# A transformer stack on eight cores: the first attention's scores stay in PSUM until both exponentials have read them

## The chip, the cores and the metric

The kernel runs on the 8 cores of one Trainium2 chip, as one program without any exchange between the cores. The metric is the device time in microseconds (us) of the slowest core; the median of several runs counts. The engines of a core are TensorE (PE, matrix multiply, its weight loads shown apart as PEld), VectorE (DVE), ScalarE (ACT), GpSimd (POOL) and SyncE (SP, which issues all DMAs here). Each engine takes its instructions in order; semaphores join them.

## The reference

The input is 2 sequences of 1024 tokens with 128 features. Four blocks follow, each with a residual and a layer norm:

```
x = layernorm(x + attention0(x))    # 16 heads of 64, causal, no bias, scores * 64**-0.5
x = layernorm(x + int8 linear(x))
x = layernorm(x + attention1(x))    # 16 heads, causal, bias, a "ghost" term in the softmax sum
x = layernorm(x + gated ffn(x))     # ternary weights
```

Only attention0 matters here: q, k and v projections, `scores = q k^T * scale`, entries above the diagonal at minus infinity, softmax along the row, times v, and the output projection.

## The kernel before

Each group of four cores has one sequence. In the first attention every core computes the whole sequence; from the second attention on each core keeps two query tiles of 128 rows.

**The rounds.** The first attention (`first_heads`) takes 8 pairs of heads in 32 rounds (`ROUNDS`), four to a pair. Round n works on two query tiles of the pair, for both heads e = 0 and 1: a big one of 1024, 896, 768 or 640 keys (n % 4 = 0 to 3) and a little one of 128, 256, 384 or 512 keys, always 1152 keys together. Precision is kept by splitting: q and k are held as a high and a low fp32r part and a score tile is the sum of three products; the exponentials are split into an f16 high part and an f16 low part.

**One round** goes through the engines like this:
- PE (`scores`, matmuls L806): 12 or 6 matmuls make a score tile of both heads, the big one in the two-bank tensors `big0` and `big1`, the little one in `small0` and `small1`. Before them PE waits until the tile of round n-1 in these banks was read.
- DVE (`negate`, L1121): one combined instruction reads the scores from PSUM, adds the causal mask (`mask`, bf16, 1024 columns), scales by -SCALE, writes the result to `p_job` in SBUF and gives the row's minimum in `neg_max`; a short instruction reads the accumulator out. It counts `neg_done`, which frees the bank.
- ACT (`exp1`): for the big tile of each head an exponential of `p_job` to f16 in `hl_job` (L992), then the fp32 exponential in place in `p_job` (L994); for the little tiles the fp32 one only. It counts `exp_done`.
- DVE (step `hi`, L1256) makes the little tiles' high parts; POOL (L609) the low parts, exponential minus high part, counted in `lo_pool`.
- SP (L525): two DMA transposes of high and low parts from `hl_job` to `pT_job`, one for each head.
- PE (`values`, L813 to L815): three rounds later (`LAG`), the weighted sums with v in `av0` and `av1`; DVE normalises them (L1149, L1150).

**Items.** Between these steps PE makes the next pair's operands: transposed weights (`qkw`, L654), k halves, q halves and v tiles (L648 to L650), one or two in a round: qkw beside the 1024-key tile, two k halves beside 896, two q halves beside 768, two v tiles beside 640 keys (pairs 0 to 3 only). They go through the banks of `small0` and `small1` (`HEAD_RING`). ACT evacuates an item's high part (L908), DVE subtracts it from PSUM for the low part (L1036, v: L1074). In a round the order on PE is: big scores, items, weighted sums of one head, little scores, weighted sums of the other head. On ACT: the items' evacuations, four big exponentials, two little ones. On DVE: minimum of head 0, the items' low parts, minimum of head 1, the high parts of round n-1, the two little minima, the normalisation. In rounds 0 to 2 further v tiles go through the `av` banks.

All engines follow one list of steps (`PLAN`) written out by hand; each engine's queue is this order with the steps of other engines left out.

The lines that the change touches:

```
pe.wait_ge(neg_done, count_of(n - 1, size, e))      # scores: the bank is free
nc.vector.tensor_tensor_reduce(out=p_of(n, e)[:, columns], in0=(big, small)[size][e][:, 0:keys],
                               in1=mask[:, S - keys:S], scale=-SCALE, scalar=-MASKED, op0=ALU.add,
                               op1=ALU.min, accum_out=neg_max[:, e, m:m + 1]).then_inc(neg_done, 1)
nc.scalar.activation(place, place, ACT.Exp, scale=-1.0, bias=bias).then_inc(exp_done, 1)
```

Of the kernel before, what the change touches and what calls it, by code (L numbers as in the profile page):

```python
# [30 lines left out]
BF16 = mybir.dt.bfloat16  # L31
# [43 lines left out]
def tile_of(n, size):  # L75

    return 7 - n % 4 if size == BIG else n % 4
# [8 lines left out]
def count_of(n, size, e):  # L86

    return 4 * n + 2 * size + e + 1
# [146 lines left out]
def layers_kernel(nc, a, out):  # L235
    with ExitStack() as ctx:
        def sb(name, shape, dt=F32, stack=ctx):
            return stack.enter_context(nc.sbuf_tensor(name, shape, dt))
# [96 lines left out]
        att = ExitStack()  # L335
        gap = sb("gap", [P, 512], F32, att)
        v_all = sb("v_all", [P, H, TB, VW], F16, att)
        mask = sb("mask", [P, S], BF16, att)
        tri = sb("tri", [P, P], F32, att)
        slot_mask = sb("slot_mask", [P, 3 * BANK], BF16, att)  # L340
        bv_bc = sb("bv_bc", [P, E], F32, att)
# [88 lines left out]
        def p_of(n, e):  # L430

            return p_job[:, 2 * e + n % 2, :]
# [21 lines left out]
            return (slice(0, D), slice(D, P)) if h % 2 == 0 else (slice(D, P), slice(0, D))  # L454


        MASKS = 7
        CONSTS = 11


        @block.sync
# [96 lines left out]
        def _(pool):  # L558
            made_here = [0]

            def ordered(ins):

                made_here[0] += 1
                ins.then_inc(consts, 1)
                pool.wait_ge(consts, made_here[0])
# [5 lines left out]
            ordered(nc.gpsimd.memset(tri[:, :], 0.0))  # L571
            ordered(nc.gpsimd.affine_select(out=tri[:, :], in_=tri[:, :], compare_op=ALU.is_ge, fill=MASKED,
                                            base=0, pattern=[[-1, P]], channel_multiplier=1))
            ordered(nc.gpsimd.memset(mask[:, 0:S - P], 0.0))
            ordered(nc.gpsimd.tensor_copy(mask[:, S - P:S], tri[:, :]))
            def largest(layer):

                pool.wait_ge(tops_ready, layer + 1)
# [56 lines left out]
        def _(pe):  # L635
# [21 lines left out]
            def item(kind, w, who, ring):  # L657
# [4 lines left out]
                bank = c.place[(kind,) + w]  # L662
                if bank in (4, 5) and scored[bank - 4]:

                    pe.wait_ge(neg_done, scored[bank - 4])
                if kind == "xT":
                    layer, j = w
                    if layer == 0:
# [117 lines left out]
            def scores(n, size):  # L786

                p, m = n // 4, tile_of(n, size)
                side, keys = p % 2, (m + 1) * P
                if n % 4 == 0 and size == BIG:  # L790
                    after("q", p, 1)
                if n == 0 and size == BIG:
                    pe.wait_ge(consts, MASKS)
                for e in range(2):
                    if n:

                        pe.wait_ge(neg_done, count_of(n - 1, size, e))
                    free(*((2 * e, 2 * e + 1) if size == BIG else (4 + e,)))
                    if size == LITTLE:
                        scored[e] = count_of(n, size, e)  # L800
                for wq, wk, first, final in ((q_hi, k_lo, True, False), (q_lo, k_hi, False, False), (q_hi, k_hi, False, True)):
                    for lo in range(0, keys, BANK):
                        cols = max(min(BANK, keys - lo), 2 * P)
                        for e in range(2):
                            r = slice(e * D, (e + 1) * D)
                            last = mm((big, small)[size][e][:, lo:lo + cols], wq[side][r, m * P:(m + 1) * P],  # L806
                                      wk[side][r, lo:lo + cols], start=first, stop=final)
                            if final and lo + BANK >= keys:
                                last.then_inc(mx_done, 1)

            def weighted(out, ph, pl, v, start, stop):

# [63 lines left out]
            for step in PLAN:  # L876
                if step[0] in ("item", "now"):
                    item(*step[1:])
                elif step[0] == "s1":
                    scores(*step[1:])  # L880
                elif step[0] == "av":
                    values(*step[1:])
                elif step[0] == "s2":
                    second_scores(*step[1:])
                elif step[0] == "av2":
                    second_values(*step[1:])
                elif step == ("heads", 1):

                    pe.wait_ge(hi_done, c.hi)
                    pe.wait_ge(lo_done, c.lo)  # L890
                elif step == ("drain", 0):

                    pe.wait_ge(neg_done, FIRST_NEGS)
                elif step == ("heads_end", 0):

                    pe.wait_ge(norm_done, FIRST_GROUPS)
                elif step == ("heads_end", 1):
                    pe.wait_ge(neg_done, FIRST_NEGS + 2 * H)
                    pe.wait_ge(norm_done, FIRST_GROUPS + H)
# [3 lines left out]
        def _(act):  # L903
# [3 lines left out]
            def evacuate(dst, src, func=copy, **kw):  # L907
                nc.scalar.activation(dst, src, func, **kw).then_inc(hi_done, 1)  # L908

            def item(kind, w, who, ring):  # L910
# [9 lines left out]
                    evacuate(qkT_hi[:, w[0] % 2, :], ps[:, 0:2 * P])  # L920
                elif kind in ("q", "k"):
                    p, half = w
                    evacuate((q_hi if kind == "q" else k_hi)[p % 2][:, half * BANK:(half + 1) * BANK], ps)
                elif kind == "a":
                    evacuate(a_all[:, joined_rows(w[0]), 0, :], ps.rearrange("p (h e) -> p h e", h=4))
                elif kind == "y":
# [52 lines left out]
            for step in PLAN:  # L979
                if step[0] in ("item", "now"):  # L980
                    item(*step[1:])
                elif step[0] == "exp1":
                    _, n, size = step
                    m, columns = tile_of(n, size), columns_of(n, size)
                    for e in range(2):
                        place, bias = p_of(n, e)[:, columns], neg_max[:, e, m:m + 1]
                        act.wait_ge(neg_done, count_of(n, size, e))
                        if size == BIG:
                            if n >= 3:

                                act.wait_ge(turned_of(n, e), 16 * (n // 3))
                            nc.scalar.activation(hl_of(n, e)[:, columns], place, ACT.Exp, scale=-1.0,  # L992
                                                 bias=bias).then_inc(hi_act, 1)
                        nc.scalar.activation(place, place, ACT.Exp, scale=-1.0, bias=bias).then_inc(exp_done, 1)  # L994
                elif step[0] == "exp2":
                    _, h, m = step

# [23 lines left out]
        def _(dve):  # L1021
# [13 lines left out]
            def rest(dst, ps, hi):  # L1035
                tt(dst, ps, raw(hi), ALU.subtract).then_inc(lo_done, 1)  # L1036

            def item(kind, w, who, ring, ps):
# [11 lines left out]
                    rest(xsT_lo[:, :], ps[:, 0:NQ], xsT_hi[:, :])  # L1050
                elif kind == "qkw":
                    rest(qkT_lo[:, w[0] % 2, :], ps[:, 0:2 * P], qkT_hi[:, w[0] % 2, :])
                elif kind in ("q", "k"):
                    p, half = w
                    r = slice(half * BANK, (half + 1) * BANK)
                    rest((q_lo if kind == "q" else k_lo)[p % 2][:, r], ps, (q_hi if kind == "q" else k_hi)[p % 2][:, r])
                elif kind == "a":
                    r = joined_rows(w[0])
                    rest(a_all[:, r, 1, :], ps.rearrange("p (h e) -> p h e", h=4), a_all[:, r, 0, :])
# [50 lines left out]

            def negate(n, size, e):

                m, columns = tile_of(n, size), columns_of(n, size)
                keys = (m + 1) * P
                if n == 0:
                    dve.wait_ge(consts, MASKS)
                dve.wait_ge(mx_done, count_of(n, size, e))
                if n >= 2:

                    dve.wait_ge(lo_pool, count_of(n - 2, LITTLE, e))  # L1120
                nc.vector.tensor_tensor_reduce(out=p_of(n, e)[:, columns], in0=(big, small)[size][e][:, 0:keys],  # L1121
                                               in1=mask[:, S - keys:S], scale=-SCALE, scalar=-MASKED, op0=ALU.add,
                                               op1=ALU.min, accum_out=neg_max[:, e, m:m + 1]).then_inc(neg_done, 1)

            def second_negate(h, m):

# [241 lines left out]
```

## Time and profile before

| what | us |
|---|---|
| time before, median of 3 runs (lowest, highest) | 435.37 (434.82, 437.65) |
| profiled execution: its own time | 437.41 |
| its span, slowest core (core 7; the cores from 428.6) | 435.6 |
| busy in the span: PE / DVE / ACT / POOL | 335.8 / 297.4 / 284.8 / 224.0 |
| first big minimum to last big minimum of the first attention begins at | 17.5 to 212.9 |

The page shows one execution on the slowest core. Its first part gives each engine's busy time, its second the span in 40 slices with the TensorE clock granted in each, its fourth the chain of work that ended last. The times of the first attention are best read from the timeline of one engine over a stretch: start, length, line, what is written from what, and in brackets the idle time ahead and who ended it. A line ending in x2 or x3 is that many like instructions merged, and its length is that of all of them. Matmuls are pipelined, so the length of a merged line reaches from the first start to the last modelled end. An instruction of ACT or DVE may be shown to start a little before the former one ends. A stretch may lack some matmul records.

### The profile page before, as it was taken

Reading aid. Unit: us, or ns where it says so; the run is one execution under the profiler, and the core shown is the slowest. Engines: PE = TensorE matmul, PEld = TensorE weight load, DVE = VectorE, ACT = ScalarE, POOL = GpSimd, SP = SyncE. Lnnn points to the kernel's source line nnn. Section 1 sums busy time; section 2 is a strip of 40 time slices with the busy share of each in tenths; the row PEclk is TensorE's granted clock in tenths of the full one; section 3 lists DMA queues with packets and bytes.
Section 4 is the critical chain, followed back from the end, with each engine's and each line's share of the span. In section 5 each row is a group of like instructions: output and inputs, shape, how many; then the busy total and the mean of one; then the engine's idle time right before and its main releaser. Section 6 shows DMA issues by size and latency. Waiting matters only on the chain.

```text
span 435.6 us, 10388 instructions; the slowest of 8 cores (428.6 to 435.6 us)
## 1 busy us (share of the span) xinstructions
PE 335.8 (77%) x3833; PEld 270.3 (62%) x3833; DVE 297.4 (68%) x786; ACT 284.8 (65%) x416; POOL 224.0 (51%) x187
## 2 busy tenths in 40 slices
PE   3677888878889879897549991175999999769583
PEld 2455666656667666676449991154776667568583
DVE  1687799958788978897715657855677777626542
ACT  2579699968989999997722143337677778516332
POOL 3018687874988987999930302004366667620000
PEclk9988899989999999998958995559899999858898
DMA  6424799999999999999998010082488878930000
GB/s 159 78 63 108 122 194 202 181 205 214 166 217 179 187 218 230 220 219 201 214 232 163 2 50 0 1 255 61 97 148 151 149 138 175 184 79 0 2 0 12
DMA packets 214385, 59.62 MB, mean 137 GB/s; under 512 B 203712, under 2 KB 212800, under 8 KB 214336
## 3 DMA queue, kind: packets, MB, share of 16 engines
q1 hardware_dynamic: 214336, 58.96, 72.7%
q8 instruction: 31, 0.51, 0.6%
q14 instruction: 18, 0.15, 0.1%
HBM read 8.48 MB, written 0.13 MB: 20 GB/s over the span
## 4 chain that ended last, share of the span: by engine, by line
PE 31%; DVE 19%; ACT 19%; DMA 13%; issue 10%; POOL 7%; DVEq 0%; SPq 0%; POOLq 0%; ACTq 0%
DMA pT_job<-hl_job 10%; POOL hl_job L609 5%; PE big L806 5%; ACT p_job L994 4%; ACT hl_two L1003 3%; ACT probs L1004 3%; ACT hl_job L992 3%; PE big L654 3%; DVE p_job L1121 3%; PE small L736 3%; ACT v_all L908 3%; DVE probs L1135 2%; DMA pT_two<-hl_two 2%; PE big L736 2%; PE small L648 2%
## 5 line engine op out<-in xcount | busy, mean ns | idle before, releaser
L609 POOL TENSOR_TENSOR hl_job<-p_job,hl_job 128x128 f16<-128x128 f32 (+7 forms) x128 | 160.4, 1288 | 40.1 <-DVE hl_job L1256 20.8
L994 ACT ACTIVATE p_job<-p_job,neg_max 128x128 f32<-128x128 f32 (+7 forms) x128 | 92.0, 763 | 0.8 <-DVE neg_max L1121 0.8
L622 POOL TENSOR_TENSOR hl_two<-probs,hl_two 128x1024 f16<-128x1024 f32 (+1 forms) x32 | 52.6, 1653 | 62.6 <-ACT probs L1004 30.9
L813 PE MATMUL av<-v_all,pT_job 128*128 128x65 f16 x576 | 61.6, 196 | 17.7 <-DMA pT_job<-hl_job 17.7
L813 PEld LDWEIGHTS av<-v_all,pT_job 128*128 128x128 f16 x576 | 53.8, 98 | 30.9 <-issue 28.8
L1121 DVE CUSTOM_DVE_ANT_0 p_job<-big,mask 128x1024 f32<-128x1024 f32 (+3 forms) x64 | 64.7, 1018 | 11.7 <-PE big L806 11.1
L992 ACT ACTIVATE hl_job<-p_job,neg_max 128x1024 f16<-128x1024 f32 (+3 forms) x64 | 62.9, 983 | 13.1 <-DMA pT_job<-hl_job 6.8
L814 PE MATMUL av<-v_all,pT_job 128*128 128x64 f16 x576 | 61.4, 197 | 0.0
L815 PE MATMUL av<-v_all,pT_job 128*128 128x65 f16 x576 | 61.2, 195 | 0.0
L815 PEld LDWEIGHTS av<-v_all,pT_job 128*128 128x128 f16 x576 | 54.5, 101 | 0.0
L814 PEld LDWEIGHTS av<-v_all,pT_job 128*128 128x128 f16 x576 | 54.3, 99 | 0.2
L1074 DVE SCALAR_TENSOR_TENSOR v_all<-av,v_scale,v_all 128x512 f16<-128x512 f32 x24 | 17.6, 749 | 23.8 <-ACT v_all L908 23.8
L1004 ACT ACTIVATE probs<-probs,neg_max 128x1024 f32<-128x1024 f32 (+1 forms) x32 | 29.1, 923 | 0.0
L1121 DVE CUSTOM_DVE_ANT_0 p_job<-small,mask 128x128 f32<-128x128 f32 (+3 forms) x64 | 28.6, 483 | 0.4 <-PE small L806 0.4
L806 PE MATMUL small<-k_lo,q_hi 64*128 64x256 f32 (+2 forms) x64 | 13.7, 413 | 18.8 <-DVE k_lo L1036 5.9
L813 PE MATMUL av<-v_all,pT_two 128*128 128x65 f16 x192 | 23.3, 204 | 6.3 <-DMA pT_two<-hl_two 4.3
L1256 DVE TENSOR_REDUCE hl_job<-p_job 128x128 f16<-128x128 f32 (+3 forms) x64 | 28.0, 478 | 0.0
L813 PEld LDWEIGHTS av<-v_all,pT_two 128*128 128x128 f16 x192 | 18.8, 103 | 12.1 <-issue 8.1
L1003 ACT ACTIVATE hl_two<-probs,neg_max 128x1024 f16<-128x1024 f32 x16 | 18.4, 1149 | 9.6 <-DVE neg_max L1135 5.3
L1135 DVE CUSTOM_DVE_ANT_0 probs<-big,slot_mask 128x1024 f32<-128x1024 f32 x16 | 19.5, 1218 | 6.6 <-PE big L650 6.6
L806 PE MATMUL big<-k_lo,q_hi 64*128 64x512 f32 (+2 forms) x128 | 22.2, 426 | 1.6 <-DVE q_lo L1036 1.6
L814 PE MATMUL av<-v_all,pT_two 128*128 128x64 f16 x192 | 23.1, 204 | 0.0
(321 smaller groups left out, 885.0 us busy)
## 6 DMA issues: line engine op xcount, KB each, us to landing
h_nat<-in_L_ffn_h_w SPq DMA_DIRECT2D x2, 1024.0 KB, 9.9
pT_job<-hl_job SPq DMA_TRANSPOSE x64, 5.0
w_qk<-in_L_attn_Wqkv_w SPq DMA_DIRECT2D x2, 512.0 KB, 8.4
w_nat<-in_L_ffn_w_w SPq DMA_DIRECT2D x3, 256.0 KB, 5.9
x_tok<-in_x SPq DMA_DIRECT2D x2, 256.0 KB, 3.9
w_qk<-in_L_attn_wq SPq DMA_DIRECT2D x8, 64.0 KB, 3.2
w_qk<-in_L_attn_wk SPq DMA_DIRECT2D x8, 64.0 KB, 4.0
w_vo<-in_L_attn_wv SPq DMA_DIRECT2D x1, 512.0 KB, 6.5
```

The source lines that it names most:

```text
L609: nc.gpsimd.tensor_tensor(hl_of(n, e)[:, WIDTH + columns.start:WIDTH + columns.stop], p_of(n, e)[:, columns], hl_of(n, e)[:, columns], ALU ...
L622: nc.gpsimd.tensor_tensor(part_of(h, m, 1), probs[:, h % 2, SLOT_KEYS[m]], part_of(h, m, 0), ALU.subtract).then_inc(pl_done, 1)
L806: last = mm((big, small)[size][e][:, lo:lo + cols], wq[side][r, m * P:(m + 1) * P], wk[side][r, lo:lo + cols], start=first, stop=final)
L813: mm(out, ph, v[:, 0:D + 1], start=start, stop=False)
L814: mm(out[:, 0:D], ph, v[:, D + 2:VW], start=False, stop=False)
L815: return mm(out, pl, v[:, 0:D + 1], start=False, stop=stop)
L992: nc.scalar.activation(hl_of(n, e)[:, columns], place, ACT.Exp, scale=-1.0, bias=bias).then_inc(hi_act, 1)
L994: nc.scalar.activation(place, place, ACT.Exp, scale=-1.0, bias=bias).then_inc(exp_done, 1)
L1003: nc.scalar.activation(part_of(h, 0, 0), place, ACT.Exp, scale=-1.0, bias=bias).then_inc(ph_act, 1)
L1004: nc.scalar.activation(place, place, ACT.Exp, scale=-1.0, bias=bias).then_inc(exp_done, 1)
L1121: nc.vector.tensor_tensor_reduce(out=p_of(n, e)[:, columns], in0=(big, small)[size][e][:, 0:keys], in1=mask[:, S - keys:S], scale=-SCALE, ...
L1135: nc.vector.tensor_tensor_reduce(out=probs[:, h % 2, SLOT_KEYS[m]], in0=(big, small)[m][h % 2][:, :], in1=masked, scale=-SCALE, scalar=-MA ...
```

## The change

The score tile is no longer copied to SBUF. q is scaled by -SCALE when it is evacuated, so PSUM holds the negated scaled scores; PE adds the mask with one more bf16 matmul for each tile and head (identity times a 128x128 mask of +1e30 above the diagonal, on the diagonal block alone); DVE takes the row's minimum with a plain reduction and writes nothing else; ACT reads the scores from PSUM for both exponentials and writes to `hl_job` and `p_job`. What frees the banks is now `exp_done` in place of `neg_done`: for the next round's scores, for the items in the little banks, and at the end of the rounds. The wait for `lo_pool` of round n-2, which guards `p_job`, moves from DVE to ACT. The mask shrinks from 1024 to 128 columns.

```diff
-        mask = sb("mask", [P, S], BF16, att)
+        mask = sb("mask", [P, P], BF16, att)
...
-            ordered(nc.gpsimd.memset(mask[:, 0:S - P], 0.0))
-            ordered(nc.gpsimd.tensor_copy(mask[:, S - P:S], tri[:, :]))
+            ordered(nc.gpsimd.tensor_scalar(mask[:, :], tri[:, :], -1.0, None, ALU.mult))
...
                 if bank in (4, 5) and scored[bank - 4]:
-                    pe.wait_ge(neg_done, scored[bank - 4])
+                    pe.wait_ge(exp_done, scored[bank - 4])
...
                     if n:
-                        pe.wait_ge(neg_done, count_of(n - 1, size, e))
+                        pe.wait_ge(exp_done, count_of(n - 1, size, e))
...
-                            last = mm((big, small)[size][e][:, lo:lo + cols], wq[side][r, m * P:(m + 1) * P],
-                                      wk[side][r, lo:lo + cols], start=first, stop=final)
-                            if final and lo + BANK >= keys:
-                                last.then_inc(mx_done, 1)
+                            mm((big, small)[size][e][:, lo:lo + cols], wq[side][r, m * P:(m + 1) * P],
+                                      wk[side][r, lo:lo + cols], start=first, stop=final and lo + BANK < keys)
+                for e in range(2):
+                    mm((big, small)[size][e][:, m * P:keys], ident_bf[:, :], mask[:, :], start=False,
+                       stop=True).then_inc(mx_done, 1)
...
                 elif step == ("drain", 0):
-                    pe.wait_ge(neg_done, FIRST_NEGS)
+                    pe.wait_ge(exp_done, FIRST_NEGS)
...
-                    evacuate((q_hi if kind == "q" else k_hi)[p % 2][:, half * BANK:(half + 1) * BANK], ps)
+                    evacuate((q_hi if kind == "q" else k_hi)[p % 2][:, half * BANK:(half + 1) * BANK], ps,
+                             scale=-SCALE if kind == "q" else 1.0)
...
-                        place, bias = p_of(n, e)[:, columns], neg_max[:, e, m:m + 1]
+                        place, bias = (big, small)[size][e][:, 0:(m + 1) * P], neg_max[:, e, m:m + 1]
...
-                        nc.scalar.activation(place, place, ACT.Exp, scale=-1.0, bias=bias).then_inc(exp_done, 1)
+                        if n >= 2:
+                            act.wait_ge(lo_pool, count_of(n - 2, LITTLE, e))
+                        nc.scalar.activation(p_of(n, e)[:, columns], place, ACT.Exp, scale=-1.0, bias=bias).then_inc(exp_done, 1)
...
+                    stt(out=q_lo[p % 2][:, r], in0=ps, scalar=-SCALE, in1=raw(q_hi[p % 2][:, r]), op0=ALU.mult,
+                        op1=ALU.subtract).then_inc(lo_done, 1)
...
-                if n >= 2:
-                    dve.wait_ge(lo_pool, count_of(n - 2, LITTLE, e))
-                nc.vector.tensor_tensor_reduce(out=p_of(n, e)[:, columns], in0=(big, small)[size][e][:, 0:keys],
-                                               in1=mask[:, S - keys:S], scale=-SCALE, scalar=-MASKED, op0=ALU.add,
-                                               op1=ALU.min, accum_out=neg_max[:, e, m:m + 1]).then_inc(neg_done, 1)
+                nc.vector.tensor_reduce(neg_max[:, e, m:m + 1], (big, small)[size][e][:, 0:(m + 1) * P], AX.X,
+                                        ALU.min).then_inc(neg_done, 1)
```

## Rows read from the trace of the kernel before

**Rows 1.** Busy time by stretch: start:end, length, each engine's busy us, clock, DMA

```profile
127.40:149.70 22.30, 19.60 (x310) 15.50 (x308) 19.99 (x57) 20.79 (x31) 20.25 (x17) 1.00 1.06 201
```

**Rows 2.** Timeline of ACT, rounds 16 to 19: start us, length, line, what

```profile
132.08 1.13 ACT L992 ACTIVATE hl_job<-p_job,neg_max 128x1024 f16<-128x1024 f32 x1
133.12 1.72 ACT L994 ACTIVATE p_job<-p_job,neg_max 128x1024 f32<-128x1024 f32 x3
134.74 1.05 ACT L908 ACTIVATE k_hi<-small 128x512 fp32r<-128x512 f32 x2
135.70 1.03 ACT L992 ACTIVATE hl_job<-p_job,neg_max 128x896 f16<-128x896 f32 x1
136.63 1.04 ACT L994 ACTIVATE p_job<-p_job,neg_max 128x896 f32<-128x896 f32 x1
...
140.59 1.29 ACT L908 ACTIVATE q_hi<-small 128x512 fp32r<-128x512 f32 x2
141.78 0.93 ACT L992 ACTIVATE hl_job<-p_job,neg_max 128x768 f16<-128x768 f32 x1
...
147.44 0.81 ACT L994 ACTIVATE p_job<-p_job,neg_max 128x640 f32<-128x640 f32 x1
```

**Rows 3.** Timeline of PE, scores and items of rounds 16, 17 and 19

```profile
127.01 0.74 PE L806 MATMUL big<-k_lo,q_hi 64*128 64x512 f32 x4
128.05 0.63 PE L806 MATMUL big<-k_hi,q_hi 64*128 64x512 f32 x4
...
130.74 0.31 PE L806 MATMUL small<-k_hi,q_hi 64*128 64x256 f32 x2
...
131.91 0.67 PE L806 MATMUL big<-k_lo,q_hi 64*128 64x512 f32 x4
132.82 0.57 PE L806 MATMUL big<-k_hi,q_hi 64*128 64x512 f32 x4
...
134.58 0.39 PE L650 MATMUL small<-xT_hi,qkT_hi 128*128 128x512 f32 x1
...
144.47 0.62 PE L806 MATMUL big<-k_lo,q_hi 64*128 64x512 f32 x4
145.28 0.52 PE L806 MATMUL big<-k_hi,q_hi 64*128 64x512 f32 x4
```

**Rows 4.** Timeline of DVE in round 17

```profile
135.42 1.29 DVE L1036 TENSOR_TENSOR k_lo<-small,k_hi 128x512 fp32r<-128x512 f32 x2 [0.83 <-ACT k_hi L908]
```

**Rows 5.** Groups by shape: line, engine, operation, shapes, count, busy us, mean ns, idle

```profile
L908 ACT ACTIVATE y_hi<-av,y_bias 128x256 fp32r<-128x256 f32 x15 | 7.1, 474 | 17.3 <-PE av L650 17.3
L994 ACT ACTIVATE p_job<-p_job,neg_max 128x256 f32<-128x256 f32 x14 | 6.3, 495 | 0.0
L1121 DVE CUSTOM_DVE_ANT_0 p_job<-big,mask 128x1024 f32<-128x1024 f32 x14 | 17.0, 1220 | 1.8 <-PE big L806 1.8
L1203 DVE TENSOR_REDUCE tops<-x_tok 128x1 f32<-128x1024 f32 x1 | 1.2, 1212 | 0.0
L744 PE MATMUL big<-ident_bf,xq_bf 128*128 128x128 bf16 x8 | 1.2, 301 | 8.8 <-DVE xq_bf L1288 8.8
```

**Rows 6.** Timeline of ACT: the last big exponentials of rounds 4 and 31

```profile
57.01 1.43 ACT L994 ACTIVATE p_job<-p_job,neg_max 128x1024 f32<-128x1024 f32 x2
...
218.87 2.04 ACT L994 ACTIVATE p_job<-p_job,neg_max 128x640 f32<-128x640 f32 x3
```

**Rows 7.** Timeline of POOL: low parts of rounds 14 and 15

```profile
126.43 4.53 POOL L609 TENSOR_TENSOR hl_job<-p_job,hl_job 128x384 f16<-128x384 f32 x4 [1.71 <-DVE hl_job L1256]
```

**Rows 8.** Timeline of SP: loads of the second attention's weights

```profile
212.45 4.96 SPq L466 DMA_DIRECT2D w_qk<-in_L_attn_Wqkv_w  x2
```

**Rows 9.** Busy time by stretch around a fall of the clock, columns as in rows 1

```profile
90.00:94.60 4.60, 1.72 (x38) 1.33 (x35) 3.06 (x9) 2.07 (x3) 3.73 (x4) 1.00 1.21 124
94.60:98.00 3.40, 3.40 (x28) 2.58 (x25) 1.12 (x3) 2.14 (x4) 1.88 (x2) 0.50 1.11 252
```

**Rows 10.** Chain of waits: start us, length, what; the big scores in that fall

```profile
95.23 2.22 PE big L806 x10
```

More of the change, by code:

```diff
@@ L454, in half_of @@
             return (slice(0, D), slice(D, P)) if h % 2 == 0 else (slice(D, P), slice(0, D))
-        MASKS = 7
-        CONSTS = 11
+        MASKS = 6
+        CONSTS = 10
         @block.sync
@@ L1052, in item @@
                     rest(qkT_lo[:, w[0] % 2, :], ps[:, 0:2 * P], qkT_hi[:, w[0] % 2, :])
-                elif kind in ("q", "k"):
+                elif kind == "q":
                     p, half = w
                     r = slice(half * BANK, (half + 1) * BANK)
-                    rest((q_lo if kind == "q" else k_lo)[p % 2][:, r], ps, (q_hi if kind == "q" else k_hi)[p % 2][:, r])
+                    stt(out=q_lo[p % 2][:, r], in0=ps, scalar=-SCALE, in1=raw(q_hi[p % 2][:, r]), op0=ALU.mult,
+                        op1=ALU.subtract).then_inc(lo_done, 1)
+                elif kind == "k":
+                    p, half = w
+                    r = slice(half * BANK, (half + 1) * BANK)
+                    rest(k_lo[p % 2][:, r], ps, k_hi[p % 2][:, r])
                 elif kind == "a":
@@ L1111, in negate @@
             def negate(n, size, e):
[L1113 to L1116, printed above, removed]
+                m = tile_of(n, size)
                 dve.wait_ge(mx_done, count_of(n, size, e))
-                if n >= 2:
-                    dve.wait_ge(lo_pool, count_of(n - 2, LITTLE, e))
-                nc.vector.tensor_tensor_reduce(out=p_of(n, e)[:, columns], in0=(big, small)[size][e][:, 0:keys],
-                                               in1=mask[:, S - keys:S], scale=-SCALE, scalar=-MASKED, op0=ALU.add,
-                                               op1=ALU.min, accum_out=neg_max[:, e, m:m + 1]).then_inc(neg_done, 1)
+                nc.vector.tensor_reduce(neg_max[:, e, m:m + 1], (big, small)[size][e][:, 0:(m + 1) * P], AX.X,
+                                        ALU.min).then_inc(neg_done, 1)
             def second_negate(h, m):
```

## The prediction

> **What bounds the kernel now.** I read the busy table by stage first, then ScalarE's timeline in the first attention, then those of TensorE and VectorE beside it. The change touches only the first attention, rounds 0 to 31, some 200 us of the span. In a steady stretch of it ScalarE is busy 20.79 of 22.30 us, VectorE 19.99, TensorE 19.60, POOL 20.25, at the full granted clock (2.4 GHz) [rows 1]. The four are close to each other, so a round lasts as long as ScalarE's work only while nobody makes ScalarE wait. Its timeline shows that almost nobody does: last big exponential of round 16 from 133.12, little ones, k evacuations at 134.74, big exponentials of round 17 at 135.70, and so on [rows 2]. That works because TensorE is ahead. The big scores of round 17 begin at 131.91 and are done at 132.82 + 0.57 = 133.39 [rows 3], while the last big exponential of round 16 runs until 133.12 + 1.13 = 134.25 [rows 2]. Scores and exponentials overlap because the bank is free as soon as VectorE has copied it to p_job. After the change the bank is free only when ScalarE has read it twice.
>
> **The new wait.** TensorE may begin the big scores of round n when the second head's last big exponential of round n-1 has ended. In round 17 that is 134.25 in place of 131.91: 2.34 us late. Behind this wait stand, on TensorE's in-order queue, the scores themselves, the mask, the round's q, k or v items, and the weighted sums; behind the items stand ScalarE's evacuations, which come ahead of the exponentials in its own queue. So the round becomes one closed chain: exponential, scores, mask, items, evacuations, four big exponentials.
>
> Its links, each from a row. A hop from engine to engine is taken as 0.1 us with 0.05 from TensorE to ScalarE (the second big scores end at 133.39 and the k item's evacuation and its remainder on VectorE follow each other at about such distances: 134.74 to 135.42 is 0.58 of evacuation and 0.1 of hop) [rows 2, 4].
> - Big scores: 1024 keys 127.01 to 128.68, 1.67; 896 keys 131.91 to 133.39, 1.48; 640 keys 144.47 to 145.80, 1.33; 768 keys issue the same columns as 640, 1.33 [rows 3].
> - Mask: one matmul of 128 bf16 columns for each head, not in the trace. Low end 0.05 in all, drained behind the scores; high end 2 x 0.301 = 0.60, the mean of the 128x128 bf16 matmuls at L744 [rows 5]. Since the twelve score matmuls overlap so that they take 1.48 together, I take 0.15.
> - Two items after them: done at 134.58 + 0.39 = 134.97, 1.58 after the scores [rows 3]. The second one's evacuation then holds ScalarE (1.05 for two) 0.48 for k and (1.29 for two) 0.60 for q or v before the next instruction starts [rows 2].
> - Four big exponentials: an instruction starts about 0.1 before the former ends (135.70 with 1.03 long, next at 136.63) [rows 2]. So 896 keys: 3 x 0.94 + 1.04 = 3.86; 1024: 3 x 1.04 + 1.13 = 4.25; 768: 3 x 0.83 + 0.93 = 3.42; 640: 3 x 0.72 + 0.81 = 2.97.
> - The minimum of the second head comes on VectorE after the remainders of both items (from 135.42, 1.29 long) [rows 4], as now; in rounds with short exponentials that adds 0.2 (768 keys) and 0.35 (640 keys, with v items).
>
> Rounds, from the end of one last big exponential to the next: 896 keys with k: 0.1 + 1.48 + 0.15 + 1.58 + 0.05 + 0.48 + 3.86 = 7.7. 768 with q: 0.1 + 1.33 + 0.15 + 1.58 + 0.05 + 0.60 + 3.42, less 0.1 for hidden hops, and 0.2 = 7.3. 640 with v: 0.1 + 1.33 + 0.15 + 1.58 + 0.05 + 0.60 + 2.97 = 6.8, and 0.35 = 7.1. 1024: the minimum (1.220 now, [rows 5]) takes the items' place: 0.1 + 1.67 + 0.15 + 1.22 + 0.1 + 4.25 = 7.5. 640 without items (pairs 4 to 7): 0.1 + 1.33 + 0.15 + 0.82 + 0.1 + 2.97 = 5.5. The last pair has one light item in two rounds: 6.9 and 6.3.
>
> Rounds 5 to 31, 27 of them: 6 x 7.5 + 6 x 7.7 + 6 x 7.3 + 3 x 7.1 + 4 x 5.5 + 6.9 + 6.3 = 191.5. Now they take from 57.01 + 1.13 = 58.14 to 218.87 + 0.81 = 219.68, 161.5 [rows 6], transposes that came late included, which longer rounds hide. **Plus 30.0.**
>
> **The other edits.**
> - Exponentials out of PSUM: an evacuation with a bias operand, 256 elements from PSUM, takes 474 ns, the exponential of 256 elements from SBUF 495 [rows 5]. 21 ns on four of them in each chain, 27 rounds: minus 2.3 (ends 0 and minus 5). The Trainium skill (VectorE: DVE Perf Modes, its section on the TRN2 errata) gives ScalarE 52 cycles at 1.2 GHz less from PSUM than from SBUF, 43 ns; by it the term would be minus 4.7 and the forecast 2.4 lower; the trace's two rows show half of that.
> - Minimum by a plain reduction: 1024 elements take 1.212 us from SBUF (L1203), the combined instruction takes 1.220 from PSUM [rows 5]. Zero on the path; ends minus 2 and plus 2.
> - The wait on POOL's lows of round n-2 goes from VectorE to ScalarE. Behind it stand all later exponentials. Cover: POOL's run with the lows of round 14 ends at 126.43 + 4.53 = 130.96 at the latest, the exponential that would wait for it starts at 132.08 - 1.04 = 131.04 [rows 2, 7]; longer rounds widen that. Zero; without that cover up to 1 us a round.
> - q's remainder becomes a three-operand instruction on VectorE, the scaling of q is free in its evacuation; the little scores wait for their exponentials, which ScalarE runs while TensorE does the big scores; POOL builds a smaller mask long before round 0. Zero each; hidden by the items' evacuations and the chain.
> - Ramp, rounds 0 to 4: the v items already make TensorE late there; plus 1 (ends 0 and 2). No DMA is added or moved past another; the transposes come later with their rounds.
> - Tail: the last transposes queue behind the next layer's weight loads, which take SP 4.96 us to issue [rows 8], and still will: the backlog ahead of them goes. Minus 1 (ends minus 5 and 0).
>
> **The clock.** In rounds of 1024 keys TensorE will be through with its work (scores and mask until 1.92 after the last exponential, two weighted sums of about 0.86 each, as between 131.05 and 131.91 [rows 3], the little scores after the qkT remainder) at about 5.2 of 7.5 us and stand idle for 2.4; in the others for 1.1 to 1.5 at the end. In the trace the clock fell once in mid-stage to half (1.2 GHz): TensorE had been busy 1.72 of 4.60 us, then came 3.40 us at 0.50 [rows 9], and the big scores, 1.33 before, took 2.22 [rows 10]. With the items behind them such a fall costs about 1.4 us in the chain (scores 0.9 and a part of the items' 1.58). The rounds of 1024 keys come near to that idling, so I take about one fall in four rounds: 27 / 4 x 1.4 = **plus 9**. Ends: none, 0; one in every round, plus 38.
>
> **Sum**: 30.0 - 2.3 + 1 - 1 + 9 = 36.7. The profiled execution took 437.41 us around a span of 435.6, 2.0 above the median of the runs (435.37), inside their scatter. It would go to 474; against the median I predict 472.
>
> **Rivals.**
> 1. The chain at the full clock: TensorE's idling is never long enough. For it: in most rounds only 1.1 to 1.5 us stand free in one piece. Against it: 2.4 in every fourth. 435.4 + 27.7 = 463, own range 455 to 467.
> 2. Half clock in nearly every round, as idle TensorE and slow scores feed each other: 435.4 + 27.7 + 38 = 501. Against it: at half clock TensorE is busy throughout, and in the trace the fall was over after 3.40 us [rows 9].
> 3. Faster: ScalarE stays the bound, and its six exponentials a round get shorter: 6 x 21 ns x 31 rounds = 3.9 us, 431.5; VectorE and POOL also lose a write and its reading. The point from which it decides: the last big exponential has to end before TensorE reaches the next big scores. Round 17 misses that by 2.34 us, and only the first rounds, held up by v items, keep it. By the 43 ns of the Trainium skill's page (VectorE: DVE Perf Modes, the same section) it would be 427.4.
>
> **How the numbers follow.** Forecast 0.55 (own range 462 to 483), rival 1 0.23, rival 2 0.15, rival 3 0.07. The range 455 to 494 holds the forecast, rival 1 and the lower edge of rival 2, about 0.8. About 1% (4.4 us) is what a measurement can tell from no change: rival 3 lies across that line, so faster 0.05, same 0.02, slower 0.93.
>
> **What would show it.** In the new profile: big scores waiting for the exponential in nearly each round from 5 on, idle ahead of them 1 to 2.5 us; ScalarE idle ahead of the first evacuation of each round, some 1.5 us; first to last big exponential about 190 us and more for rounds 5 to 31; minima of 1024 keys near 1.2 us with no read of the accumulator after them; exponentials from PSUM some 20 to 40 ns shorter; mask pairs adding under 0.3 us to the scores; a handful of falls of the clock between 60 and 240 us; nothing changed in the second attention. Wrong it would be if the scores of round n start without that wait, or if the rounds keep near 6 us.

## The result and the profile after

The changed kernel takes 478.45 us (median of four executions, three of them 477.89 to 478.56), the kernel before 435.73 us: a ratio of 1.097, 95% interval 1.0922 to 1.1018, **42.7 us slower**. The medians count every execution, but the ratios, here and below, leave out those in which one die's granted clock was lower than the other's (the fourth one here, of 494.68 us, and one each in e3, e6 and e7). The forecast was 472 with a range of 455 to 494.

The profiled execution took 478.34 us, its slowest core (core 4) has a span of 476.4. From the page of the changed kernel (busy time by engine, share of the span, number of instructions; the chain that ended last, by engine; three of the costliest groups with count, busy us, mean ns of one, and the idle time just before them with what ended most of it):

```profile
span 476.4 us, 10451 instructions; the slowest of 8 cores (470.3 to 476.4 us)
PE 351.8 (74%) x3961; PEld 285.7 (60%) x3961; DVE 296.6 (62%) x658; ACT 279.7 (59%) x416; POOL 223.1 (47%) x186
...
PE 37%; ACT 21%; DVE 20%; issue 14%; DMA 4%; POOL 3%; SPq 0%; DVEq 0%; POOLq 0%; ACTq 0%
...
L994 ACT ACTIVATE hl_job<-big,neg_max 128x1024 f16<-128x1024 f32 (+3 forms) x64 | 60.9, 952 | 14.3 <-DVE neg_max L1125 13.4
...
L999 ACT ACTIVATE p_job<-big,neg_max 128x1024 f32<-128x1024 f32 (+3 forms) x64 | 61.1, 954 | 0.0
L805 PE MATMUL big<-k_lo,q_hi 64*128 64x512 f32 (+2 forms) x128 | 24.1, 451 | 41.3 <-ACT p_job L999 39.7
```

VectorE and ScalarE are busy for about as long as before (297 and 285 us then), so for these two the longer span is idle time, and in the chain that ended last ScalarE has 21% now, 19% before. The last row is the reading that matters: in front of the first of the big scores TensorE stood idle for 41.3 us, and 39.7 of these ended when an exponential into p_job ended (L999). The groups of L994 and L999 are the exponentials that now read the big scores out of PSUM.

The waits of core 4 between 60 and 255 us show the closed chain link by link (engine, tile and line, what was waited for: us in total, times, longest):

```profile
DVE neg_max L1125 <- PE big L809: 51.3, 26, 3.6
...
PE big L805 <- ACT p_job L999: 34.7, 26, 3.1
...
ACT k_hi L909 <- PE small L649: 21.3, 7, 3.6
...
ACT hl_job L994 <- DVE neg_max L1125: 11.6, 13, 2.1
ACT q_hi L909 <- PE small L649: 10.5, 6, 1.7
```

All 26 big scores that begin in this stretch (rounds 5 to 30) wait for the exponential, 1.3 us on average (34.7 / 26). ScalarE in turn waits for the items behind those scores (k 21.3, q 10.5) and, in rounds of 1024 and of 640 keys, for the minimum (11.6). TensorE waits for ScalarE, ScalarE for TensorE: that is the chain of the prediction.

In the timeline of ScalarE (start us, length, line, what; in brackets the idle time before) it looks like this; the first rows are rounds 13 and 14, of 896 and 768 keys (the kernel before has such rounds, 17 and 18, in [rows 2]), the last two the ends of rounds 4 and 31, where it had [rows 6]:

```profile
129.47 1.28 ACT L909 ACTIVATE k_hi<-small 128x512 fp32r<-128x512 f32 x2 [3.47 <-PE small L649]
130.65 1.00 ACT L994 ACTIVATE hl_job<-big,neg_max 128x896 f16<-128x896 f32 x1
131.53 1.01 ACT L999 ACTIVATE p_job<-big,neg_max 128x896 f32<-128x896 f32 x1
...
133.48 1.00 ACT L999 ACTIVATE p_job<-big,neg_max 128x896 f32<-128x896 f32 x1
134.37 0.84 ACT L999 ACTIVATE p_job<-small,neg_max 128x256 f32<-128x256 f32 x2
136.94 1.28 ACT L909 ACTIVATE q_hi<-small 128x512 fp32r<-128x512 f32 x2 [1.74 <-PE small L649]
138.12 0.89 ACT L994 ACTIVATE hl_job<-big,neg_max 128x768 f16<-128x768 f32 x1
...
62.74 1.12 ACT L999 ACTIVATE p_job<-big,neg_max 128x1024 f32<-128x1024 f32 x1
...
260.04 0.81 ACT L999 ACTIVATE p_job<-big,neg_max 128x640 f32<-128x640 f32 x1
```

ScalarE has nothing to do for 3.47 us ahead of the evacuations of round 13, whose scores and items ran at the half clock from 125.3 us on, and for 1.74 us in round 14; in [rows 2] such evacuations followed the little exponentials at once. TensorE, same stretch, with the fall of the clock at 94.5 us (round 9) and round 2 of the ramp ahead of it:

```profile
37.60 1.01 PE L805 MATMUL big<-k_lo,q_hi 64*128 64x512 f32 x4 [1.75 <-ACT p_job L999]
...
39.83 0.40 PE L809 MATMUL big<-mask,ident_bf 128*128 128x128 bf16 x2
...
94.57 1.11 PE L805 MATMUL big<-k_lo,q_hi 64*128 64x512 f32 x4 [2.17 <-ACT p_job L999]
...
96.20 0.98 PE L805 MATMUL big<-k_hi,q_hi 64*128 64x512 f32 x4
...
134.62 0.61 PE L805 MATMUL big<-k_lo,q_hi 64*128 64x512 f32 x4 [1.31 <-ACT p_job L999]
...
135.39 0.54 PE L805 MATMUL big<-k_hi,q_hi 64*128 64x512 f32 x4
135.87 0.29 PE L809 MATMUL big<-mask,ident_bf 128*128 128x128 bf16 x2
...
137.21 0.39 PE L649 MATMUL small<-xT_hi,qkT_hi 128*128 128x512 f32 x1
```

The last big exponential of round 13 ends at 133.48 + 1.00 = 134.48, the scores of round 14 begin at 134.62, the second item ends at 137.21 + 0.39 = 137.60, its evacuation ends about 138.2, and the next big exponential starts at 138.12. Nothing of this overlaps the big exponentials of the round before any more. In the fall the big scores of a 896-key round take 96.20 + 0.98 - 94.57 = 2.61, where such scores took 1.48 at the full clock [rows 3].

Busy time by stretch (start:end, length, busy us of PE, PEld, DVE, ACT and POOL with their counts, granted clock, DMA share, GB/s); the stretches are half clock in the ramp, the time before the fall at 94.5 and the fall itself (compare [rows 9]), and rounds 16 to 19 from end to end (the same four rounds as [rows 1]):

```profile
36.50:43.30 6.80, 5.70 (x22) 4.49 (x23) 2.43 (x4) 3.23 (x7) 5.07 (x5) 0.50 0.79 174
90.00:94.50 4.50, 1.76 (x39) 1.44 (x35) 3.83 (x9) 4.20 (x5) 2.68 (x3) 1.00 1.29 163
94.50:97.90 3.40, 3.33 (x16) 2.58 (x17) 0.46 (x1) 0.45 (x2) 3.40 (x3) 0.51 0.82 156
148.60:177.60 29.00, 21.63 (x318) 17.37 (x318) 19.93 (x40) 20.20 (x30) 20.65 (x18) 0.94 0.78 164
```

The four rounds take 29.0 us where [rows 1] took 22.3, with VectorE, ScalarE and POOL busy for about as long (19.9, 20.2 and 20.7 after 20.0, 20.8 and 20.3) and TensorE for 21.6 after 19.6, with one fall among them. No engine became the bound; all four idle more.

**Where the time went.** Core 7 was the slowest before (span 435.6), core 4 is now (476.4). Up to the end of round 4: 58.1 before, 62.74 + 1.12 = 63.9 after, +5.7. Rounds 5 to 31: 161.5 before [rows 6], 260.04 + 0.81 - 63.86 = 197.0 after, +35.5. The rest: 215.9 and 215.6, -0.3. Up to rounding that is +40.8, the difference of the two spans.

A round is measured from the end of the second head's last big exponential to the same point of the next round. The lengths in all kernels that ran (median of rounds 5 to 31, the slowest core of each profile, us; falls are stretches at half clock that begin between 55 us and the end of round 31). The row "before" is that of the slowest core; rounds 5 to 31 took 152.1 to 156.7 on its other seven, and no fall stands in them on cores 0 to 3.

| kernel | 1024 keys | 896, k | 768, q | 640, v | 640, no item | rounds 5 to 31 | falls |
|---|---|---|---|---|---|---|---|
| before | 6.55 | 5.68 | 5.62 | 6.07 | 4.34 | 161.5 | 3 |
| after | 7.38 | 9.07 | 7.15 | 6.98 | 5.38 | 197.0 | 6 |
| e1_wait_big | 7.33 | 9.06 | 7.16 | 6.95 | 5.31 | 200.6 | 8 |
| e2_wait_little | 6.56 | 6.46 | 6.22 | 6.62 | 4.31 | 164.2 | 0 |
| e3_warm | 7.38 | 7.65 | 8.62 | 6.97 | 5.38 | 194.6 | 4 |
| e4_no_mask | 7.19 | 9.10 | 7.05 | 6.90 | 5.17 | 197.7 | 7 |
| e5_warm_all | 7.38 | 7.68 | 7.14 | 6.97 | 5.37 | 188.5 | 0 |
| e6_psum_little | 6.58 | 6.42 | 6.19 | 6.55 | 4.46 | 166.1 | 0 |
| e7_psum_big | 7.39 | 9.18 | 7.15 | 6.96 | 5.38 | 198.5 | 7 |
| e8_split | 7.42 | 6.53 | 6.23 | 6.45 | 4.95 | 170.9 | 0 |

### The profile page after: what moved, and what is told of

Its sections match the earlier page's. It is cut to its first block, busy times and chain, and to the rows that moved or that the text cites. A ratio compares the mean times of both kernels' runs of the same rounds, so it can differ in the third digit from the quotient of the medians.

```text
span 476.4 us, 10451 instructions; the slowest of 8 cores (470.3 to 476.4 us)
## 1 busy us (share of the span) xinstructions
PE 351.8 (74%) x3961; PEld 285.7 (60%) x3961; DVE 296.6 (62%) x658; ACT 279.7 (59%) x416; POOL 223.1 (47%) x186
## 4 chain that ended last, share of the span: by engine, by line
PE 37%; ACT 21%; DVE 20%; issue 14%; DMA 4%; POOL 3%; SPq 0%; DVEq 0%; POOLq 0%; ACTq 0%
PE big L805 11%; ACT p_job L999 7%; DVE neg_max L1125 6%; ACT hl_two L1008 3%; ACT probs L1009 3%; ACT hl_job L994 3%; PE small L647 3%; ACT v_all L909 3%; PE big L653 3%; PE small L735 2%; DVE probs L1138 2%; PE small L649 2%; PE small L648 2%; POOL hl_job L608 2%; DMA pT_two<-hl_two 2%
## 5 line engine op out<-in xcount | busy, mean ns | idle before, releaser
L1125 DVE TENSOR_REDUCE neg_max<-big 128x1 f32<-128x1024 f32 (+3 forms) x64 | 64.6, 1019 | 57.6 <-PE big L809 57.6
L994 ACT ACTIVATE hl_job<-big,neg_max 128x1024 f16<-128x1024 f32 (+3 forms) x64 | 60.9, 952 | 14.3 <-DVE neg_max L1125 13.4
L999 ACT ACTIVATE p_job<-big,neg_max 128x1024 f32<-128x1024 f32 (+3 forms) x64 | 61.1, 954 | 0.0
L805 PE MATMUL big<-k_lo,q_hi 64*128 64x512 f32 (+2 forms) x128 | 24.1, 451 | 41.3 <-ACT p_job L999 39.7
L805 PEld LDWEIGHTS big<-k_lo,q_hi 64*128 64x128 f32 x128 | 11.8, 210 | 46.1 <-ACT p_job L999 38.3
L999 ACT ACTIVATE p_job<-small,neg_max 128x128 f32<-128x128 f32 (+3 forms) x64 | 30.6, 540 | 0.7 <-DVE neg_max L1125 0.5
L1125 DVE TENSOR_REDUCE neg_max<-small 128x1 f32<-128x128 f32 (+3 forms) x64 | 28.1, 480 | 0.0
L909 ACT ACTIVATE k_hi<-small 128x512 fp32r<-128x512 f32 x15 | 9.0, 597 | 27.1 <-PE small L649 26.5
```

Of the source, the lines that this page charges most:

```text
L999: nc.scalar.activation(p_of(n, e)[:, columns], place, ACT.Exp, scale=-1.0, bias=bias).then_inc(exp_done, 1)
L1125: nc.vector.tensor_reduce(neg_max[:, e, m:m + 1], (big, small)[size][e][:, 0:(m + 1) * P], AX.X, ALU.min).then_inc(neg_done, 1)
```

## The experiments

The theory: the exponentials' hold on the big banks closes a chain, and that chain with its falls of the clock is the whole loss. The rivals: the mask, the little banks, or the exponentials themselves carry a part of it. Times are medians with the ratio to the kernel before, timed on the same chip.

### e1: the wait alone

The kernel before, its copy to p_job, its mask and its exponentials unchanged; only the big scores wait one step longer.

```
-    pe.wait_ge(neg_done, count_of(n - 1, size, e))
+    pe.wait_ge(exp_done if size == BIG else neg_done, count_of(n - 1, size, e))
```

> The kernel before with one line changed: the big scores of round n wait for the big exponentials of round n-1 instead of for the minimum; scores are still copied to SBUF, mask and minimum as before. Theory (the closed chain through the big bank is the loss): about 478, 470 to 486, rounds of 896 keys near 9 us and the others near 7.3 as in the changed kernel. Rival (the loss is in the other edits, mask on TensorE and exponentials from PSUM): 436 to 442.

Measured: 482.08 us, ratio 1.1028 (1.0967 to 1.1088). The waits of its slowest core, 60 to 255 us:

```profile
PE big L806 <- ACT p_job L994: 38.9, 26, 3.3
...
ACT k_hi L908 <- PE small L650: 22.3, 11, 3.8
```

Nothing reads the scores a second time here, and yet the rounds have the changed kernel's lengths within 0.07 us, and the two waits are about as large (34.7 and 21.3 there). The wait alone makes the loss. What the other edits do nearly cancels; we put it down to shorter exponentials against the mask, both measured below, and no run takes the two apart.

### e2: the little banks alone

The kernel before; little scores, and the items in the little banks, wait for the little exponentials.

```
-    pe.wait_ge(neg_done, scored[bank - 4])
+    pe.wait_ge(exp_done, scored[bank - 4])
...
-    pe.wait_ge(neg_done, count_of(n - 1, size, e))
+    pe.wait_ge(neg_done if size == BIG else exp_done, count_of(n - 1, size, e))
```

> The kernel before, but the little scores and the items in the little banks wait for the little exponentials instead of for the minima; the big bank as before. Theory: ScalarE does the little exponentials while TensorE does the next big scores, so little is lost: 436 to 442. Rival (the items' wait for the little bank closes a chain as well): 455 or more.

Measured: 444.39 us, ratio 1.0175 (1.0124 to 1.0225), some 8 us. Waits, 60 to 220 us:

```profile
PEld small L648 <- ACT p_job L994: 18.8, 15, 1.9
...
ACT k_hi L908 <- PE small L650: 5.4, 6, 1.1
ACT q_hi L908 <- PE small L650: 5.1, 6, 1.1
```

The items (L648) wait for the little exponential up to 1.9 us, and the rounds with items are 0.55 to 0.78 longer than before; rounds 5 to 31 take 164.2 to 165.3 on all eight cores, where the kernel before has 152.1 to 161.5. So this wait isn't free by itself, and the expectation was a little low. In the changed kernel it shows once, for 1.3 us in all: there the big scores have to be waited for first, and by then the little exponentials are done.

### e3 and e5: the price of the falls

The changed kernel with matmuls that do nothing useful (128 x 128, into a part of an output bank that no one reads), put ahead of the wait of the big scores, where TensorE would idle. In e3 30 of them, in the rounds of 896 keys only; in e5 in every round from 5 on, 4, 30, 18 or 10 of them in rounds of 1024, 896, 768 and 640 keys.

```
+    if size == BIG and n >= 5:                   # e3: and n % 4 == 1
+        pe.wait_ge(norm_done, n - LAG - 1)
+        for _ in range(WARM[n % 4]):             # e3: 30
+            mm(av_ps[(n - LAG) % 2][:, 3 * P:4 * P], ident_bf[:, :], ident_bf[:, :], start=True, stop=True)
```

> The changed kernel with 30 dummy matmuls of 128 columns on TensorE ahead of the wait for the big bank in each 896-key round from round 5 on (they write unused columns of an accumulator bank that nobody reads then); nothing else. Theory (in these rounds the clock falls because TensorE idles 2.2 us ahead of the scores, and scores and items at half clock cost 1.4 to 1.6 us): rounds of 896 keys go from 9.1 to 7.6 us, no falls of the clock between 60 and 240 us, 466 to 471. Rival (the 896-key round is long by its own chain, the clock does not matter): 477 to 480.

Measured: 475.69 us, ratio 1.0876 (1.0762 to 1.0991); the profiled execution took 473.68. The rounds of 896 keys went to 7.65 as expected, on every core. On the slowest core (core 4) the rounds of 768 keys that follow them went from 7.15 to 8.62: four falls stand there now, at the next idle time. The other seven cores kept only one or two falls each, all of them at the same place, where a round of 896 keys passes into one of 768, and their rounds 5 to 31 take 190.0 to 191.6. So most falls were filled away and some moved on; the time was outside the expectation.

> As the kernel with dummy matmuls in the 896-key rounds, but with 4, 30, 18 and 10 dummies ahead of the big scores of rounds of 1024, 896, 768 and 640 keys, each run shorter than the idle time there. Theory (what is left of the falls only moved to other rounds): no fall of the clock between 60 and 240 us, rounds of 7.4, 7.65, 7.15 and 7.0 or 5.4 us throughout, 460 to 468. Rival (keeping TensorE busy costs as much as the falls did): 474 or more.

Measured: 469.65 us, ratio 1.0772 (1.0702 to 1.0843). No fall between 55 us and the end of round 31 on any core, and rounds 5 to 31 take 188.4 to 188.7 on all eight. On core 4 the scores of round 9 begin at 92.3 us here; the same lengths of time before and after that point, where the changed kernel has the fall:

```profile
87.80:92.30 4.50, 3.41 (x68) 3.06 (x65) 3.79 (x9) 4.23 (x5) 2.69 (x3) 1.00 0.84 184
92.30:95.70 3.40, 3.36 (x32) 2.61 (x33) 1.25 (x2) 1.19 (x4) 3.40 (x3) 1.00 1.14 238
```

TensorE is busy for 3.41 of 4.50 us where it was 1.76, and the clock stays at its full level (2.4 GHz). The falls cost 197.0 - 188.5 = 8.5 us on the slowest cores (6.5 to 10.3 over the cores of the changed kernel), the chain without them is 188.5. The total came out 1.7 us above the expected band; the two slowest cores ran their later stages longer (217 and 219 us after round 31, the others 211 to 213), at a mean granted clock of 0.88 to 0.89 against 0.92 to 0.93.

### e4: without the mask matmuls

The two mask matmuls of each size and round are left out (and with them the mask).

> The changed kernel without the mask matmuls; the mask is left out, so rows attend to later keys of their own diagonal block. Theory: a mask pair adds 0.1 to 0.2 us to the chain of a round, so 3 to 6 us in all: 472 to 475. Rival (the full-width matmul between the half-width ones costs much more): 465 or less.

Measured: 478.21 us, ratio 1.0944 (1.0872 to 1.1016): no gain where 3 to 6 us were expected. The rounds got shorter, by 0.19 (1024 keys), 0.10 (768), 0.08 and 0.21 (640), which is 6 x 0.19 + 6 x 0.10 + 3 x 0.08 + 4 x 0.21 = 2.8 us; but seven falls stand in place of six, some of them 6.8 us long, and rounds 5 to 31 take 197.7 (195.1 to 199.7 on the eight cores, 195.0 to 198.8 in the changed kernel). Our reading is that TensorE with less to do idles more, and that the clock takes the gain back. All eight cores fit it: their falls last 27 to 38 us in all, 17 to 27 in the changed kernel, while rounds 5 to 31 take 197 on average in both. No run tests it alone.

### e6 and e7: either half of the change

Exponentials out of PSUM, mask by TensorE and plain minimum for the little tiles only (e6) or for the big ones only (e7); the other size as before, with the combined instruction and the copy.

```
+    pe.wait_ge(neg_done if size == BIG else exp_done, count_of(n - 1, size, e))     # e6
+    pe.wait_ge(exp_done if size == BIG else neg_done, count_of(n - 1, size, e))     # e7
```

> The changed kernel with the big tiles as before (combined instruction with mask, copy to SBUF, bank freed by the minimum) and only the little tiles kept in PSUM. Theory (the loss is the chain through the big bank; the little one costs only what the little wait alone cost, 8 us): 438 to 447, no falls of the clock in mid-stage. Rival (the mask matmul, the plain minimum or the exponentials from PSUM cost, whatever the bank): 455 or more.

Measured: 445.73 us, ratio 1.0222 (1.0154 to 1.029). The little half costs what its wait alone cost in e2 (444.39), with the same lengths of the rounds within 0.15.

> The changed kernel with the little tiles as before (combined instruction, copy to SBUF, little banks and items freed by the minimum) and only the big tiles kept in PSUM. Theory: the little wait is hidden behind the big one, so undoing it gives back next to nothing: 472 to 480. Rival (the two waits add up): 466 to 470.

Measured: 484.94 us, ratio 1.1108 (1.1028 to 1.1188). Every kind of round and rounds 5 to 31 (198.5) are the changed kernel's. The little half adds nothing to the big half, though it costs 10 us alone. That e7 is slower as a whole than the changed kernel comes, in its profile, from later stages on cores 2 and 3; core 2 and core 0 between 340 and 420 us:

```profile
340.00:420.00 80.00, 75.31 (x665) 60.42 (x666) 56.69 (x132) 56.36 (x75) 45.35 (x28) 0.80 0.73 128
340.00:420.00 80.00, 73.51 (x741) 55.09 (x739) 58.53 (x142) 57.74 (x76) 47.34 (x29) 0.98 0.78 145
```

Core 2 did 665 matmuls at a granted clock of 0.80, core 0 741 at 0.98. None of the edits touches this stage, so kernels are compared by rounds 5 to 31 where their totals differ by this.

### e8: can the chain be cut?

e7 with another order on TensorE: big scores of head 0, then the items, then big scores of head 1, each head with its own wait.

```
-    steps += [("s1", n, BIG)] + items + turn + values[0]
+    steps += [("s1", n, BIG, (0,))] + items + [("s1", n, BIG, (1,))] + turn + values[0]
```

> As the kernel with only the big tiles in PSUM, but TensorE makes the big scores of head 0 as soon as that head's exponentials have ended, then the items, then the big scores of head 1. The matmuls of the two heads no longer run side by side, some 0.8 us more of TensorE a round. Theory (the chain costs because scores, mask and items all come after the last exponential): most of the loss comes back, 440 to 455, and ScalarE's idle ahead of the evacuations shrinks to under 0.5 us. Rival (reading the scores from PSUM is itself the cost, or TensorE's lost side-by-side work weighs as much): 465 or more.

Measured: 454.03 us, ratio 1.0414 (1.0353 to 1.0476). 30.9 of the 49.3 us that e7 lost come back. Waits, 60 to 235 us:

```profile
DVE neg_max L1139 <- PE big L813: 26.9, 45, 0.9
...
ACT hl_job L998 <- DVE neg_max L1139: 14.0, 26, 1.9
...
ACT q_hi L913 <- PE small L650: 3.8, 6, 0.6
ACT k_hi L913 <- PE small L650: 3.8, 6, 0.7
```

ScalarE's wait ahead of the evacuations, 21.3 us for k, is down to 3.8, since the items run while head 1's exponentials still do, and no fall stands in rounds 5 to 31 on any core. The expectation had this wait below 0.5 us each; it is 0.6. The rounds of 1024 keys stayed at 7.42: only the light qkw item stands between the heads there, and head 0's scores, free to start earlier, still begin at 136.47, behind weighted sums of which the last starts at 136.35. This version is the best with the big scores held in PSUM, and is still slower than the kernel before; no other order was tried.

## Why the prediction was right, and where it was not

**The chain: right.** Its lengths were forecast at 7.5, 7.7, 7.3, 7.1 and 5.5 us. Without falls (e5) they are 7.38, 7.68, 7.14, 6.97 and 5.37; the stage 188.5 against 191.5 - 2.3 = 189.2. e1 shows that the wait alone makes them. The idle time of TensorE ahead of the scores was put at 1 to 2.5 us; on core 4, the last pair apart, it is about 2.2 ahead of 896 keys, 1.3 ahead of 768, 0.8 ahead of 640 and 0.2 to 1.1 ahead of 1024.

**The clock: right in number and price.** One fall in four rounds at 9 us was forecast; there are six in 27 rounds (at 63.8, 94.5, 125.3, 156.0, 186.7 and 214.0 on core 4), one in nearly every turn of four rounds, for 8.5 us. TensorE's free time in a 1024-key round was put at 2.4 us; 2.17 stand ahead of the scores at 94.57. One reading of the trace before was short: the clock fell not once but twice in mid-stage on core 7 (0.50 also from 200.4 to 203.8 us), and once more as the rounds end, at 217.5 us, so the 161.5 us of the sum had falls in it already. The sum over 27 rounds took 1.4 us for each fall; the rounds that carry one are 9.07 against 7.68, 1.39 more. What the prediction did not see is that a fall is not tied to the rounds of 1024 keys: as e3 shows, once that idle time is filled the next one can get the fall. Nor does the longest wait have to bring one: on core 4 the 3.10 us ahead of the scores of round 29, at 243.02 us, did not. The Trainium skill (TensorE: Matmul & The Clock Gate, its section on HAM oscillation) describes such a loop for a matmul kernel, in which a DMA wait that comes back in every turn lowers the clock in every turn; the trace agrees for nearly every turn, with a wait for the exponential, and a turn of four rounds.

**The ramp: the step that missed.** It was priced at +1 with ends 0 and 2, because late v items would cover the wait. Measured on the same core it is +5.2 on core 4 (58.6 to 63.9) and +2.0 on core 7 (58.1 to 60.1). The timeline of TensorE shows why: round 2's scores stand 1.75 us waiting for the exponential, and then run at the half clock (1.2 GHz; 0.50 for 6.80 us from 36.5 us on core 4, 0.51 for 3.40 on core 7). The v items didn't cover this round; round 2 takes 11.0 us on core 4 and 10.0 on core 7, from 7.3 before. e3 and e5 tell the two apart, as their ramp is the changed kernel's: on five of their cores no half clock falls into round 2, and it takes 8.4 us. So the wait costs 1.1 there, and the half clock 1.6 to 2.6 more. The prediction counted falls from round 5 on only; the kernel before has two in the ramp (at 22.9 and 40.0 us on core 7), the changed one three (22.7, 36.3 and 46.6; on core 4 22.9, 36.5 and 50.2), and what the wait does to them was left out of both ends. Between the slowest cores the three terms missed by +4.7 (5.7 for 1), -1.2 (35.5 for 36.7, falls and exponentials included) and +0.7 (-0.3 for -1), together and up to rounding the 4.1 us between the sum and the spans' +40.8.

**The choice of core.** The sum was made on core 7, whose rounds 5 to 31 took 161.5 us; the other seven took 152 to 157, with longer later stages (217.8 to 219.2 us against 215.9). On core 7 the change cost 471.9 - 435.6 = 36.3 us, as in the sum; on the others 39 to 46. So the sum was right for the core that it was made on, and the forecast is low for the most part because another core was the slowest afterwards (476.4 against 471.9). The slowest core of this profile had the most lateness to absorb, and the longer rounds did absorb it, as the prediction said: before, core 7's weighted sums waited 12.3 us for transposes between 58 and 220 us, core 0's 6.4; in the changed kernel core 4's wait for none between 60 and 255 us.

**The little wait: right in the sum, not as argued.** It was priced at zero, since ScalarE runs the little exponentials during the big scores. That holds because the big scores are late (e7: no difference); with the big scores early it costs some 8 us (e2).

**The small terms.** Exponentials by shape: 1024 elements 1114 ns where they took 1135, 896 elements 1005 for 1032; the little ones of 128 elements, 388 for 386, gained nothing. From the groups by shape of the kernel before (two rows) and of the changed kernel:

```profile
L994 ACT ACTIVATE p_job<-p_job,neg_max 128x1024 f32<-128x1024 f32 x14 | 15.9, 1135 | 0.0
L994 ACT ACTIVATE p_job<-p_job,neg_max 128x896 f32<-128x896 f32 x14 | 14.4, 1032 | 0.0
```

```profile
L999 ACT ACTIVATE p_job<-big,neg_max 128x1024 f32<-128x1024 f32 x14 | 15.6, 1114 | 0.0
L999 ACT ACTIVATE p_job<-big,neg_max 128x896 f32<-128x896 f32 x14 | 14.1, 1005 | 0.0
L1125 DVE TENSOR_REDUCE neg_max<-big 128x1 f32<-128x1024 f32 x13 | 15.8, 1219 | 7.0 <-PE big L809 7.0
L999 ACT ACTIVATE p_job<-small,neg_max 128x128 f32<-128x128 f32 x14 | 4.5, 388 | 0.0
L809 PE MATMUL big<-mask,ident_bf 128*128 128x128 bf16 x54 | 8.3, 239 | 0.0
```

That is 21 to 27 ns in the big tiles' rows here, and 28 to 33 in the exponentials that write hl_job (1142 to 1114, 1037 to 1004); 21 had been taken. The Trainium skill's figure (VectorE: DVE Perf Modes, its section on the TRN2 errata) of 52 cycles, 43 ns, isn't reached in any of them. The minimum takes 1219 ns by a plain reduction, 1220 by the combined instruction [rows 5]: zero, as forecast, but for the read of the accumulator, 83 ns, that followed the combined one. The mask was taken at 0.15 us a round; e4 has 0.08 to 0.21. The tail was forecast at -1; -0.3 between the slowest cores, -1.6 on core 7, -2.6 to -6.2 on the others, each against itself.

**The rivals.** The chain at full clock (463) is what e5 made by force, 469.65; its slowest core has the chain (+27.0, for 27.7 forecast), a ramp 3.5 longer (61.6 for 58.1) and a rest 3.2 longer (219.1 for 215.9). Half clock in nearly each round (501) didn't come: one round in four has it. Faster (431.5) is out: ScalarE was not left as the bound, it idles 3.47 and 1.74 us ahead of the evacuations shown above.

## What to carry to other kernels

A copy out of PSUM that looks like waste may be what lets two engines overlap: before taking it away, ask from when on the bank is free again, and walk the engines that then wait for each other round the whole loop; here shorter exponentials (4 in each round by some 28 ns, 27 rounds: 3.0 us) were bought with a chain 188.5 - 161.5 = 27 us longer on the slowest core, and some 35 longer on the cores without a fall before (152.1 to 153.8). If a bank must be held, put work that doesn't need it between the scores of the two heads (e8), and price TensorE's idle time twice, once as waiting and once for the clock that falls behind it, the ramp included. Make the sum on a typical core too, not only on the slowest one, whose lateness a longer loop absorbs.

## What the runs showed of the hardware

- The falls follow TensorE's idling here and could be filled away: with matmuls of no use in the gaps the stage ran at full clock throughout and was 8.5 us shorter (e5), though TensorE did more. Filling one gap in four left one or two falls on seven cores and moved four to the next gap on the eighth (e3). Without the mask matmuls (e4) the rounds were shorter and the falls longer, and the stage took as long (197 on average over the cores in both).
- In several profiles two cores had a lower granted clock than the other two of their die in the later stages: 0.80 on core 2 and 0.98 on core 0 of e7 between 340 and 420 us, with 665 matmuls done against 741 in these 80 us. The pair was 2 and 3 in e5 and e7, 4 and 5 in e4, 6 and 7 in e1. What sets it off is open.
